# Edge and node phases of a GAT layer: default rows in the edge phase, finished rows in the sums

### What is the reference?

```python
# layer 2 (GAT), 8 heads of 64
h = x @ W.T
e = leaky_relu((h[src] . a_src) + (h[dst] . a_dst)) * (1 + et_emb[edge_type]) * edge_weight
e = exp(e - max over edges of dst)
alpha = e / (sum over edges of dst + 1e-10)
out = segment_sum(h[src] * alpha, dst) + x
y = layernorm(out) * ln_gamma + ln_beta
x = layernorm(x + y)                       # input of layer 3
# layer 3 (attention over the same edges): out = segment_sum(alpha * v[dst], src)
x = layernorm(x + out)                     # final
```

### Which lines change?

`node_gat` is dropped. In the GAT layer's `edge_products` a new `DefaultRows` computes, two node tiles with each edge tile, `x3` of every node as if it had no incoming edge, using the variance of each row (`s.var`), which the feed-forward phase now copies out: GpSimd adds beta, VectorE multiplies x by a row's ratio and gamma and adds the two, and the norm follows; both tiles of a pair have gamma multiplied in by VectorE. The source scores no longer come from VectorE over `values`: a second folded matrix (`W` times `a_src`, in fp32r parts) is multiplied with the transposed rows into the same PSUM tile as the key scores. `weighted_sums` becomes `gat_rows`, which gathers the key rows, adds them on TensorE, applies both norms and scatters the finished rows over `x3`. In the fourth layer's `edge_products` a new `NormedCopy` loads every `x3` tile, normalizes it and stores it to `out`. Cut to its core:

```diff
+def gat_rows(nc, s, order, name, values, weights, keys, table, out, affine, small):
 
...
+        U = 8
         sums = ChainedSums(nc, f, s, order, values, weights, keys)
...
+
+        @f.block.gpsimd
+        def _(pool):
+            def step(t):
+                t2, t7 = t.back(2), t.back(7)
                 if t.exists(ET):
-                    sp.wait_ge(a_steps, AS * t.m + AS)
-                    sp.dma_start(rows(s.edge_out, t.m), a[:, t.slot(4), :]).then_inc(stored[t.slot(4)], 16)
-            tiles(sp, ET, 4, step)
+                    r = t.slot(8)
+                    if t.reuses(8):
+                        pool.wait_ge(y_done, t.m - 7)
+                        pool.wait_ge(y2_done, t.m - 7)
+                        pool.wait_ge(gathered[r], 16 * t.turn(8))
+                    gather(nc, t, order.key_idx, table, xk[:, r, :], gathered[r])
+                if t2.exists(ET):
+                    if t2.m == 0:
+                        pool.wait_ge(params, 32)
+                    pool.wait_ge(gathered[t2.slot(8)], 16 * t2.turn(8) + 16)
+                    if t2.reuses(4):
+                        pool.wait_ge(y2_done, t2.m - 3)
+                    nc.gpsimd.tensor_tensor(xb[:, t2.slot(4), :], xk[:, t2.slot(8), :], shift[:], ALU.add).then_inc(xb_done, 1)
+                if t7.exists(ET):
+                    scatter_rows(nc, pool, t7, order.final_idx, z, z_done, out, scattered, last=N - 1)
...
-                    z = sums.ps_z[t.slot(2)][:, 0:H]
-                    dve.wait_ge(sums.summed_z, t.m + 1)
-                    if not (t.known() and t.m == ET - 1):
-                        dve.wait_ge(sums.carried_z, t.m + 1)
-                    if small:
-                        st(nc.vector.tensor_scalar(rz[:, r, H:2 * H], z, small, None, ALU.add))
-                        z = rz[:, r, H:2 * H]
-                    st(nc.vector.reciprocal(rz[:, r, 0:H], z))
-                    if t.reuses(4):
-                        dve.wait_ge(stored[r], 16 * t.turn(4))
-                    if not (t.known() and t.m == ET - 1):
+                    sums.scale(dve, t)
+                    sums.select(dve, t)
+                if t.known() and t.m == 1:
+                    dve.wait_ge(params, 32)
+                if t2.exists(ET):
+                    dve.wait_ge(sums.summed_z, t2.m + 1)
+                    if not (t2.known() and t2.m == ET - 1):
+                        dve.wait_ge(sums.carried_z, t2.m + 1)
+                    nc.vector.tensor_scalar(rz[:, t2.slot(4), H:2 * H], sums.ps_z[t2.slot(2)][:, 0:H], small, None, ALU.add).then_inc(z_added, 1)
+                if t3.exists(ET):
+                    dve.wait_ge(y_done, t3.m + 1)
+                    n1.chunk(dve, t3, ps_y[t3.slot(2)][:])
+                if t2.exists(ET):
+                    dve.wait_ge(z_added, t2.m + 1)
+                    nc.vector.reciprocal(rz[:, t2.slot(4), 0:H], rz[:, t2.slot(4), H:2 * H]).then_inc(rz_done, 1)
+                if t3.exists(ET):
+                    n1.moments(dve, t3)
+                if t2.exists(ET):
+                    r = t2.slot(4)
+                    dve.wait_ge(rz_done, t2.m + 1)
+                    if t2.reuses(2):
+                        dve.wait_ge(y_done, t2.m - 1)
+                    if not (t2.known() and t2.m == ET - 1):
                         for h in range(2):
-                            dve.wait_ge(sums.carried[h], t.m + 1)
-                    st.last(nc.vector.tensor_tensor(
-                        a[:, r, :].rearrange("p (b h d) -> p b h d", b=2, d=DH), sums.sum_heads(t),
-                        rz[:, r, 0:H].rearrange("p (b h) -> p b h", b=2).unsqueeze(3).to_broadcast([P, 2, H // 2, DH]), ALU.mult))
-            tiles(dve, ET, 2, step, peeled=2)
+                            dve.wait_ge(sums.carried[h], t2.m + 1)
+                    nc.vector.tensor_tensor(
+                        a[:, t2.slot(2), :].rearrange("p (b h d) -> p b h d", b=2, d=DH), sums.sum_heads(t2),
...
 
         @f.block.scalar
         def _(act):
-            def step(t):
-                if not (t.known() and t.m == 0):
+            nc.scalar.preload_act_table(ACT.Sqrt)
+
+            def step(t):
+                t3, t5, t6 = (t.back(k) for k in (3, 5, 6))
+                if t.exists(ET) and not (t.known() and t.m == 0):
                     sums.carry(act, t)
-            tiles(act, ET, 0, step)
+                if t6.exists(ET):
...
+                    if t6.reuses(4):
...
-                sums.sums(pe, t, (a_steps, lambda n: AS * n), (a_steps, lambda n: AS * n))
-            tiles(pe, ET, 0, step)
+                if t.exists(ET):
+                    sums.sums(pe, t, (a_done, lambda n: n), (a_done, lambda n: n))
+                t = t.back(2)
+                if t.exists(ET):
+                    pe.wait_ge(a_done, t.m + 1)
+                    pe.wait_ge(gathered[t.slot(8)], 16 * t.turn(8) + 16)
+                    if t.reuses(2):
+                        pe.wait_ge(centred_done, t.m - 1)
+                    add_tiles(pe, s, ps_y[t.slot(2)][:], (xk[:, t.slot(8), :], a[:, t.slot(2), :])).then_inc(y_done, 1)
+            tiles(pe, ET, 2, step, U)
...
+class NormedCopy:
+
...
+        return [Tile(t.i, 2 * t.b + j, 2 * t.u) for j in range(2)]
+
+    def move(self, sp):
+        def step(t):
+            if t.exists(NT):
+                b = t.slot(8)
+                if t.reuses(8):
+                    sp.wait_ge(self.stored[b], 16 * t.turn(8))
+                sp.dma_start(self.rows[:, b, :], rows(self.source, t.m)).then_inc(self.loaded[b], 16)
+            t = t.back(7)
+            if t.exists(NT):
+                b = t.slot(8)
+                sp.wait_ge(self.applied, t.m + 1)
+                sp.dma_start(rows(self.out, t.m), self.rows[:, b, :]).then_inc(self.stored[b], 16)
+        tiles(sp, NT, 7, step, 8)
+        for b in range(8):
+            sp.wait_ge(self.stored[b], 16 * (NT // 8))
...
+    def moments(self, dve, t):
+        r = t.slot(4)
+        for j, n in enumerate(self.pair(t)):
+            dve.wait_ge(self.loaded[n.slot(8)], 16 * n.turn(8) + 16)
...
+            self.nc.vector.bn_aggr(self.mv[:, r, j, :], self.st[:, r, j, :]).then_inc(self.averaged, 1)
...
+    def root(self, act, t):
...
+        self.nc.scalar.activation(self.dev[:, r, :], self.mv[:, r, :, 1], ACT.Sqrt, bias=self.eps).then_inc(self.rooted, 1)
...
+    def scale(self, dve, t):
...
+        self.nc.vector.reciprocal(self.rs[:, r, :], self.dev[:, r, :]).then_inc(self.inverted, 1)
...
+        self.nc.vector.scalar_tensor_tensor(self.shifts[:, r, :], self.mv[:, r, :, 0], -1.0, self.rs[:, r, :],
...
+    def apply(self, act, t):
+        r = t.slot(4)
...
+        for j, n in enumerate(self.pair(t)):
...
+            self.nc.scalar.activation(here, here, ACT.Identity, bias=self.shifts[:, r, j:j + 1],
+                                      scale=self.rs[:, r, j:j + 1]).then_inc(self.applied, 1)
...
+class DefaultRows:
+
...
+        def step(t):
+            if t.exists(NT):
+                b = t.slot(4)
+                if t.reuses(4):
+                    sp.wait_ge(self.combined, t.m - 3)
+                sp.dma_start(self.x[:, b, :], rows(self.source, t.m)).then_inc(self.loaded[b], 16)
+            t = t.back(6)
+            if t.exists(NT):
+                b = t.slot(8)
+                sp.wait_ge(self.applied, t.m + 1)
+                sp.dma_start(rows(self.out, t.m), self.y[:, b, :]).then_inc(self.stored[b], 16)
+        tiles(sp, NT, 6, step, 8)
+        for b in range(8):
+            sp.wait_ge(self.stored[b], 16 * (NT // 8))
...
+    def prepare(self, pool, t):
...
+        for n in (a, b):
+            pool.wait_ge(self.loaded[n.slot(4)], 16 * n.turn(4) + 16)
+            if n.reuses(8):
+                pool.wait_ge(self.stored[n.slot(8)], 16 * n.turn(8))
+            tt(self.y[:, n.slot(8), :], self.x[:, n.slot(4), :], self.shift[:], ALU.add).then_inc(self.made, 1)
...
+    def deviations(self, act):
+        self.nc.scalar.activation(self.dev1[:], self.s.var[:], ACT.Sqrt, bias=self.s.eps).then_inc(self.devs, 1)
+        self.nc.scalar.activation(self.dev2[:], self.s.var[:], ACT.Sqrt, bias=self.s.eps_squared, scale=1.0 + EPS).then_inc(self.devs, 1)
...
+    def own_gain(self, dve, t, j):
+        n = self.pair(t)[j]
+        dve.wait_ge(self.loaded[n.slot(4)], 16 * n.turn(4) + 16)
...
+        self.nc.vector.scalar_tensor_tensor(self.own[:, j, :], self.x[:, n.slot(4), :], self.r[:, bass.ds(n.m, 1)], self.gain[:],
+                                            ALU.mult, ALU.mult).then_inc(self.own_done, 1)
+
+    def combine(self, dve, t, j):
...
+        self.nc.vector.tensor_tensor(here, self.own[:, j, :], here, ALU.add).then_inc(self.combined, 1)
+
+    def chunk(self, dve, t, j):
+        dve.wait_ge(self.combined, 2 * t.m + 1 + j)
+        self.nc.vector.bn_stats(self.st[:, t.slot(4), j, :], self.y[:, self.pair(t)[j].slot(8), :]).then_inc(self.chunked, 1)
...
+    def moments(self, dve, t, j):
...
```

(239 more changed lines are left out.)

222 lines of the change are left out of this document (67 added, 155 removed).

### Where does the old version spend its time?

The page is one execution under the profiler, slowest core; times in us unless marked ns, Lnnn a source line. Parts: engine busy times, 40 slices in busy tenths (PEclk is TensorE's granted clock), DMA queues, the critical chain, the costliest instruction groups (busy, mean ns, idle before and its releaser), DMA issues. The chain is left out here.

```text
span 2618.5 us, 41440 instructions
## 1 busy us (share of the span) xinstructions
PE 2184.1 (83%) x10580; PEld 1697.7 (65%) x10580; DVE 1637.1 (63%) x4478; ACT 1192.1 (46%) x2587; POOL 1209.4 (46%) x1030
## 2 busy tenths in 40 slices
PE   4469949996999996996999949977567589999775
PEld 3347738885888884774777738866222178888664
DVE  8758849996322323553799944459799932222397
ACT  3123338897222222332799933324477732222255
POOL 3545326775454442001788735510799622222075
PEclk8679979998999997998999969988899889999855
DMA  2153347775555554114699743423799831112153
GB/s 92 7 170 125 109 150 229 243 246 199 175 174 175 175 172 139 57 60 147 187 265 267 223 144 115 118 91 136 259 357 368 320 121 56 56 60 61 59 178 142
DMA packets 212729, 420.76 MB, mean 161 GB/s; under 512 B 47100, under 2 KB 48860, under 8 KB 211872
## 3 DMA queue, kind: packets, MB, share of 16 engines
q1 hardware_dynamic: 156960, 275.05, 30.7%
q0 software_dynamic: 55680, 144.72, 19.2%
HBM read 284.28 MB, written 148.32 MB: 165 GB/s over the span
## 5 line engine op out<-in xcount | busy, mean ns | idle before, releaser
L642 POOL DMA_INDIRECT qkv_xo<-x_d,other_idx x80 | 76.2, 952 | 442.9 <-PE qkv_ps_tk L631 414.9
L1370 DVE TENSOR_TENSOR qkv_prod<-qkv_ps_k,qkv_q 128x512 f32<-128x512 f32 x80 | 55.3, 692 | 313.0 <-PE qkv_ps_k L624 313.0
L1867 POOL DMA_INDIRECT ffn_x<-edge_out_d,place x80 | 125.8, 1573 | 238.8 <-DMA ffn_x<-x_d 225.2
L1411 ACT ACTIVATE values<-qkv_ps_v 128x512 f32 (+1 forms) x80 | 47.8, 598 | 392.6 <-PE qkv_ps_v L624 392.6
L1057 PE MATMUL agg_ps_r<-agg_v,agg_sel 128*128 128x256 f32 x320 | 132.6, 556 | 52.1 <-DVE agg_a L1192 27.2
L642 POOL DMA_INDIRECT res_g<-edge_out_d,place x80 | 109.9, 1374 | 142.7 <-DMA res_shift<-in_gat_b 127.2
L1359 DVE TENSOR_TENSOR qkv_x_o_lo<-qkv_ps_to,qkv_x_o_hi 128x512 fp32r<-128x512 f32 x80 | 55.3, 691 | 178.2 <-ACT qkv_x_o_hi L1399 178.2
L1604 PE MATMUL res_ps_y<-res_x,packed 128*128 128x512 f32 x160 | 92.4, 660 | 80.5 <-DMA res_x<-x_d 41.1
L942 ACT ACTIVATE agg_hi<-agg_ps_t 128x512 fp32r<-128x512 f32 x80 | 47.9, 599 | 226.7 <-PE agg_ps_t L631 226.7
L1661 POOL TENSOR_TENSOR sage_y<-sage_x,sage_half 128x512 f32<-128x512 f32 x80 | 103.7, 1296 | 84.8 <-ACT sage_z L696 66.3
L456 POOL DMA_INDIRECT table_d<-pay,slot x80 | 105.8, 1323 | 62.9 <-issue 62.9
(11 more groups left out here) (350 smaller groups left out, 7113.9 us busy)
## 6 DMA issues: line engine op xcount, KB each, us to landing
edge_out_d<-agg_o SPq DMA_DIRECT2D x80, 256.0 KB, 2.0
sage_x<-in_x SPq DMA_DIRECT2D x80, 256.0 KB, 3.2
x_d<-sage_z SPq DMA_DIRECT2D x80, 256.0 KB
qkv_nodes<-x_d SPq DMA_DIRECT2D x80, 256.0 KB, 2.9
xb_d<-qkv_nodes SPq DMA_DIRECT2D x80, 256.0 KB, 2.6
ffn_x<-x_d SPq DMA_DIRECT2D x80, 256.0 KB, 4.5
ffn_xb<-xb_d SPq DMA_DIRECT2D x80, 256.0 KB, 3.6
x_d<-ffn_z SPq DMA_DIRECT2D x80, 256.0 KB, 4.2
```

What stands on the lines that cost most here:

```text
L642: nc.gpsimd.indirect_dma_start(out=out, out_offset=None, in_=table, in_offset=bass.IndirectOffsetOnAxis(ap=idx[:, t.m:t.m + 1], axis=0)).t ...
L1370: nc.vector.tensor_tensor(prod[:, b, :], ps_k[:], q[:, b, :], ALU.mult).then_inc(k_read, 1)
L1867: nc.gpsimd.indirect_dma_start(out=x[:, r, :], out_offset=None, in_=s.edge_out, in_offset=bass.IndirectOffsetOnAxis(ap=order.place[:, t.m: ...
```

### How fast was the old version?

| | |
|---|---|
| time, median of 3 | 2621.41 us (2620.12 to 2621.57) |
| profiled execution, own time | 2620.34 us |
| its span | 2618.5 us |
| mean granted clock of TensorE | 0.908 |
| busy PE / DVE / ACT / POOL | 2184.1 / 1637.1 / 1192.1 / 1209.4 us |
| DMA packets, bytes | 212729, 420.76 MB, mean 161 GB/s |

### What did the forecast say?

TensorE was taken to bound the GAT edge products, and a full VectorE, with the DMA full as well, the node phase. Terms -107 + 71 + 16 = -20 us gave 2602 us, range 2568 to 2672.

### Did it help?

The kernel now needs 4.5% more time.

| | before | after |
|---|---|---|
| time, median of 4 | 2621.49 us | 2738.47 us (2732.92 to 2744.23) |
| ratio to before, 95% interval | | 1.0447 (1.0425 to 1.047) |
| span of the profiled execution | 2618.5 us | 2731.2 us |
| mean granted clock of TensorE | 0.908 | 0.873 |

What follows compares the result with a forecast made beforehand.

Steps and rivals of the forecast that it cites:

- 107 us saved: Node phase and sums: 343 us go; sums carrying the norms for 40 tiles take 236 us with filling and draining.
- 71 us lost in the GAT edge products: GAT edge products: 40 tiles times 1.5 us more each, plus 11 us at the ends.
- 16 us elsewhere: Copied norms cost 8 us at the ends of the last edge products; the feed-forward variance copy costs about 8.
- gather, load and store now share one ring. I take 6.0 us: GAT edge products: with GpSimd's two additions beside two gathers, a tile was put at 6.0 us, from about 4.5.
- The 12 small matmuls that add the source scores: GAT edge products on TensorE: 12 more matmuls a tile at about 0.12 us each, giving 5.8 us a tile.
- The default norms for VectorE fit under that: GAT edge products: VectorE's default norms were claimed to fit under the 6.0 us a tile.
- The ring of division, sums, residual matmuls, statistics and next division: New sums: these wait for one another, about 1.4, 1.9, 0.8 and 0.9 us, estimated 5.3 us a tile.
- some half-clock stretches: New sums: allowance for TensorE at half clock, included in the estimated 5.3 us a tile.
- the strongest contrary case: New sums: TensorE stays at half clock, 0.50; ring 7.8 us a tile, 100 us more; no chance of its own.
- the node phase goes whole: From the start of the sums to the next layer's first weights, all 343 us were claimed to go.
- the copied norms hide under TensorE: Last edge products: the copied norms hide under TensorE but for 8 us at the ends.
- the small terms: Feed-forward variance copy, about 8 us, and copied norms at the ends of the last edge products, 8 us.

### Why the prediction failed

The forecast was 20 us faster: 107 us saved where the node phase goes and the sums take over its norms, 71 us lost in the GAT edge products, 16 us elsewhere. Cut at the same events of both traces, it came out as 60 saved, 158 lost (150 of them between the first transpose and the last values of the edge products) and 15 elsewhere.

- **Main cause: the edge products, and in them a ring through the gathers.** They were put at 6.0 us a tile and took 8.2 (4.45 before). 56 us of the loss come from the ring. GpSimd does the gathers and the default rows' additions in one order, so the gathers of the next edge tile stand behind an addition that waits for a load. That load stands in its queue behind a store, and the store waits for a norm that ScalarE does only after the copies of the present edge tile. With the additions merely put two edge tiles later in GpSimd's program, all work kept, the kernel took 2682.69 us instead of 2738.47. The step that failed is "gather, load and store now share one ring. I take 6.0 us": the ring was named, and its turn mis-sized, 15.6 us for two tiles in the trace, 7.8 each.
- **What the ring hid.** With it opened by that move, a tile still takes 6.75 us, not 5.8 or 6.0. The 12 small matmuls that add the source scores cost about what was forecast: 0.11 us apart, where the forecast took 0.12, by which its own sum would be 5.9 and not 5.8. The tiles at the full clock do take 5.8 us; but the granted clock of the stage is 0.83, after 1.00 before, and most other tiles take 7.4 to 7.5 at a mean clock of 0.77. The forecast took the full clock for granted in this stage. So of the way from 4.45 to 8.2 us a tile, 1.35 is the forecast work, 0.95 stays when the ring is open, and 1.45 is the ring.
- **"The default norms for VectorE fit under that" failed too.** With the ring open VectorE is busy 219 of 220 us, because its instructions on two SBUF tiles stand still during GpSimd's additions: 870 to 1219 ns each, and 727 to 748 without those additions. With the source-score matmuls left out as well, TensorE's busy time falls to 167 of 220 us and the time only from 2682.69 to 2677.76 us, within the runs' spread. The Trainium skill, SBUF — State Buffer, section "SBUF: two separate sides", states that a VectorE instruction with two SBUF inputs and a GpSimd instruction that reads SBUF take a shared pair of ports as a lock for a whole instruction; the trace agrees (a 128x2 instruction took 2.68 us while two additions of 2.49 us together ran, and such instructions took 151 ns on average without additions).
- **The sums.** The ring of division, sums, residual matmuls, statistics and next division is there and takes 4.9 to 5.1 us at the full clock where nothing else holds it, near the 5.3 forecast; the mean is 6.4, which over 39 turns is 43 of the missing 47 us. The allowance for "some half-clock stretches" was too small: the mean clock there is 0.80, not the 0.50 of the strongest contrary case. The other hold is GpSimd's on the second norm's input, 1316 ns on average where it takes 730 alone. In the trace both lengthen a turn: turns at a mean clock of 0.75 without that hold took 6.75 us, and turns at the full clock with it 6.2. No run removed either of the two. With TensorE's matmul of the key rows moved ahead of the newer tile's sums, the stage fell by 15 us and the hold rose to 1946 ns.
- **Right:** that the node phase goes whole, that the copied norms hide under TensorE in the last edge products (358.8 us after 360.3), and the small terms in the main: 12 us in the feed-forward phase (8 forecast) and about 4 in and behind the last edge products (8 forecast).

A slower result had been given a chance of 0.30, and the strongest way named to it was TensorE at half clock through the new sums (about 2701 us); the larger part of the loss came from the edge products instead. The change loses even without its ring: at 2682.69 us it is 60 us behind the kernel before, since the removed phase gave back only 60 us and the edge products still run at 6.75 us a tile instead of 4.45.

### What carries over to other kernels?

When spare work is hung on a phase, look at each in-order queue that it enters, not at the engine's busy time: an addition that waits for a load, ahead of a gather, makes the gather wait for that load, and if the load waits for something the gather feeds, the turn of that ring is the new period. Put the waiting work behind the work that must not wait, by as many tiles as the rings allow. Before giving VectorE and GpSimd elementwise work at the same time, count the VectorE instructions that read two SBUF tiles.

### What did the hardware show?

- VectorE's two-SBUF-input instructions were held for the length of GpSimd's additions whatever their own size: 151 ns became 555 on average in the changed kernel and 960 with the additions moved, for 128x2 elements, while statistics of one 128x512 input stayed at 675 to 678 ns.
- The granted clock of the edge products was 1.00 in the kernel before, with TensorE busy throughout, 8 matmuls of 8 columns at the end of each tile and neither default rows nor their transfers. With 20 such matmuls and the default rows it was a mix of the two levels, 1.00 and 0.50: 0.84 on average without GpSimd's additions and 0.83 with them moved, TensorE busy at least 219 us of 220. Without the 12 new matmuls it was 0.91, but TensorE was then busy only 167 us of 220, so which of these lowered the clock is not shown.
